# Token-list scatters in pairs, and the second-layer weight copies in other slabs, in a transformer layer with six experts

**Profiler page.** How to read it: one execution, slowest core, us unless ns; L and a number is a source line. 1 busy time by engine, 2 the same in 40 slices (tenths; PEclk the granted TensorE clock), 3 DMA queues, 4 the chain that set the end, 5 groups by cost and what they waited for, 6 DMA issues and landing times.

```text
span 1591.8 us, 22563 instructions; the slowest of 8 cores (1560.7 to 1591.8 us)
## 1 busy us (share of the span) xinstructions
PE 1489.3 (94%) x7425; PEld 677.4 (43%) x7425; DVE 586.8 (37%) x1328; ACT 425.0 (27%) x580; POOL 614.8 (39%) x646
## 2 busy tenths in 40 slices
PE   5999999899999999989898799999999999999995
PEld 1443344344444444443343344444444444444442
DVE  3777777644455445433522112222212222211100
ACT  2786355213222222210111122222122212122121
POOL 2114455301212221431113355555555455555451
PEclk9999999899999999999999899999999999999998
DMA  9996959995988989993669977799899997777994
GB/s 183 228 237 158 163 84 108 123 147 132 176 143 169 160 166 162 162 167 84 243 222 179 149 125 125 129 225 192 126 222 189 220 197 130 124 129 123 212 160 64
DMA packets 239809, 256.09 MB, mean 161 GB/s; under 512 B 177024, under 2 KB 177408, under 8 KB 236992
## 3 DMA queue, kind: packets, MB, share of 16 engines
q0 software_dynamic: 78576, 159.33, 59.5%
q1 hardware_dynamic: 161120, 95.33, 27.2%
HBM read 608.09 MB, written 100.14 MB: 445 GB/s over the span
## 4 chain that ended last, share of the span: by engine, by line
PE 83%; DMA 6%; DVE 4%; issue 3%; POOL 2%; another core or an unknown queue 1%; ACT 1%; DVEq 0%; SPq 0%; ACTq 0%; POOLq 0%
PE P L912 29%; PE P L938 14%; PE P L826 7%; PE P L838 7%; PE P L696 6%; PE P L879 6%; PE P L741 6%; PE P L671 4%; DMA wA<-ew_bf,ft 2%; PE P L725 1%; DMA xsA<-x 1%; DMA wq_sb<-wq 1%; DMA xr<-x 1%; PE TB L754 1%
## 5 line engine op out<-in xcount | busy, mean ns | idle before, releaser
L1304 DVE TENSOR_TENSOR hr<-sR,P 128x1024 bf16<-128x1024 f32 x69 | 84.3, 1221 | 575.4 <-PE P L912 556.7
L912 PE MATMUL P<-wA,gt 128*128 128x512 bf16 x832 | 185.4, 381 | 11.9 <-DMA wA<-ew_bf,ft 11.9
L1481 ACT ACTIVATE yb<-P,tw 128x1024 f32<-128x1024 f32 x69 | 76.9, 1114 | 396.5 <-PE P L938 371.8
L912 PE MATMUL P<-wC,gt 128*128 128x512 bf16 x736 | 162.6, 379 | 0.0
L572 POOL DMA_INDIRECT out<-yb,tidx x69 | 111.3, 1614 | 90.4 <-DMA out<-yb,tidx 46.4
L912 PE MATMUL P<-wB,gt 128*128 128x512 bf16 x640 | 143.2, 382 | 2.9 <-DMA wB<-ew_bf,ft 2.7
L838 PE MATMUL P<-xT,fc 128*128 128x512 bf16 x512 | 123.8, 384 | 8.2 <-DVE hb L1237 5.3
L912 PEld LDWEIGHTS P<-wA,gt 128*128 128x128 bf16 x832 | 81.6, 98 | 111.3 <-issue 14.6
L671 PE MATMUL P<-wq_sb,xT 128*128 128x512 bf16 x512 | 121.6, 393 | 5.1 <-DVE w L999 2.8
L826 PE MATMUL P<-xT,fc 128*128 128x512 bf16 x512 | 122.7, 383 | 2.9 <-ACT xT L1403 1.4
L1488 ACT ACTIVATE sR<-P 128x1024 f32<-128x1024 f32 x69 | 70.7, 1024 | 189.4 <-PE P L912 138.2
(11 more groups left out here) (187 smaller groups left out, 1851.1 us busy)
## 6 DMA issues: line engine op xcount, KB each, us to landing
ew_bf<-ew POOLq DMA_DIRECT2D x6, 4096.0 KB
xr<-x SPq DMA_DIRECT2D x32, 512.0 KB, 9.0
ew_bf<-ew POOLq DMA_DIRECT2D x6, 2048.0 KB
ln_rows<-ln SPq DMA_DIRECT2D x32, 256.0 KB, 5.2
xT<-xt POOLq DMA_DIRECT2D x7, 1024.0 KB, 36.6
xsA<-x SPq DMA_DIRECT2D x8, 512.0 KB, 18.3
xsC<-x SPq DMA_DIRECT2D x8, 512.0 KB, 17.2
xsD<-x SPq DMA_DIRECT2D x8, 512.0 KB, 14.5
```

What stands on the lines that cost most here:

```text
L912: ins = t.matmul(Pm[m][:, h*512:(h+1)*512], gt_v[n % 6][:, c, :], w13_v[k][:, m, c, h*512:(h+1)*512], start=(c == 0), stop=(c == NC_K - 1))
L1304: v.tensor_tensor(out=hr_b[n % 4][:], in0=sR[:], in1=Pm[1][:], op=OP.mult).then_inc(s_hrow, 1)
L1481: s_.activation(out=y_b[n % 3][:], in_=Pm[2][:], func=AF.Copy, scale=tw[:, i:i+1]).then_inc(s_yev, 1)
```

**Old kernel.**

| what | value |
|---|---|
| median of 3 runs | 1655.06 us (1605.4, 1655.06, 1825.86) |
| profiled execution | 1593.32 us |
| its span, slowest core | 1591.8 us (cores 1560.7 to 1591.8) |
| TensorE matmul busy | 1489.3 us (94%) |
| VectorE / ScalarE / GpSimd busy | 37% / 27% / 39% |
| chain that ended last | TensorE 83%, DMA 6%, VectorE 4% |

**Computes.**

```python
def attn(x, Wq, Wk, Wv, Wr):                  # per batch element
    query, key_, value = x @ Wq, x @ Wk, x @ Wv
    alpha = softmax(query * SCALE, axis=-1)
    global_query = sum(query * alpha, axis=1)
    p = global_query[:, None, :] * key_
    beta = softmax(p * SCALE, axis=-1)
    global_key = sum(p * beta, axis=1)
    return query + (global_key[:, None, :] * value) @ Wr

def ffn(x, ...):                              # 6 experts, top 2
    probs = sigmoid(x @ gate_w.T + gate_b)
    w, idx = top_k(probs, 2);  w = w / (sum(w) + 1e-08)
    y = sum over e of ge[:, e] * ((silu(x @ ew1[e].T) * (x @ ew3[e].T)) @ ew2[e].T)
    z = silu(x @ fc1.T) * (x @ fc2.T) @ fc3.T
    return y + z

x = x + attn(layernorm(x), ...)
x = x + ffn(layernorm(x), ...)
```

**Change tried.** The scatters are issued two at a time behind the scalings of tiles of slabs 0 to 5, the first 48 of them; of group 6, four follow the loop and four wait for the fourth output half of slab 5, and group 7 goes in a row as before. The six `copy2` were at tiles 0 to 2 of slabs 3 and 4, and are now at the places of `COPY2_AT`. `copy13` stays.

```diff
-        SCATTER_AT = {(0, 3): 0, (1, 3): 1, (2, 1): 2, (3, 1): 3, (4, 0): 4, (4, 3): 5,
-                      (5, 0): 6}
+        PAIRS_AT = [(0, 3), (0, 4), (1, 0), (1, 1), (1, 3), (1, 4), (2, 0), (2, 1),
+                    (2, 2), (2, 3), (2, 4), (3, 0), (3, 1), (3, 2), (3, 3), (3, 4),
+                    (4, 0), (4, 1), (4, 2), (4, 3), (4, 4), (4, 4), (5, 0), (5, 0)]
+        COPY2_AT = [(0, 3), (3, 0), (3, 2), (4, 0), (4, 2), (5, 0)]
...
-                def scatter(grp):
-                    g.wait_ge(s_pos, grp + 1)
-                    if grp == 0:
+                def scatter(lo, hi):
+                    g.wait_ge(s_pos, lo // 8 + 1)
+                    if lo == 0:
                         g.wait_ge(s_zst, 48)
-                    for c in range(8 * grp, 8 * grp + 8):
+                    for c in range(lo, hi):
                         g.indirect_dma_start(
...
                         if q == 0 and s < 3:
                             copy13(3 + s)
-                        if q < 3 and 3 <= s < 5:
-                            copy2(3 * (s - 3) + q)
-                        if (s, q) in SCATTER_AT:
-                            scatter(SCATTER_AT[s, q])
-                scatter(NSLAB - 1)
+                        for e, at in enumerate(COPY2_AT):
+                            if at == (s, q):
+                                copy2(e)
+                        for pair, at in enumerate(PAIRS_AT):
+                            if at == (s, q):
+                                scatter(2 * pair, 2 * pair + 2)
+                scatter(48, 52)
+                g.wait_ge(t_y, 8 * 5 + 4)
+                scatter(52, 56)
+                scatter(56, 64)
```

**Outcome.** Run time went up by 1.1%.

The kernel became slower by 1.1%: over twenty executions of each, the ratio to the kernel before is 1.0111, with a 95% interval of 1.0074 to 1.0148. The medians are 1609.95 us after and 1606.95 us before; both medians hold executions in which the cores of one die, or one core, ran disturbed and long, and the ratio and the times given for the experiments leave those out. The forecast was 8 us faster, in the middle of "no change"; the time came out on the other side.

A forecast was written before the change was run, and what follows sets the result against it. Matmuls were taken to bound the shared feed-forward stage. From about 1600 us, less 8 us for cut scatter bursts, with a few microseconds added for a disturbed median, it predicted 1596 us, 8 times in 10 between 1576 and 1660 us.

The forecast's parts named there:

- no change: Whole kernel: time within 2% of the kernel before, chance 0.77; faster by over 2% had 0.15, slower 0.08.
- TensorE bounds the slab phase: Shared feed-forward over eight slabs: matmuls bound the kernel, TensorE busy 54.99 of 63 us from 677 to 740 us.
- GpSimd's own issue time is not on the path: Scatters on GpSimd: about 1 us issue each, not needed until the list is read; only what they delay could count.
- The copies move the same bytes: Weight copies, one far earlier, one about 40 us later: same bytes, DMA engines nearly full in both places, nothing counted.
- The share of 0.86: Slab phase, 677 to 740 us: how busy the DMA engines were, beside TensorE at 54.99 of 63 us.
- A burst of eight scatters makes ScalarE late: Group 6 scatters: ScalarE evicts a transpose 8.18 us late; cutting bursts returns 12 us at best, two thirds taken, 8.
- The 9 us at one burst: Group 6 burst from 703.43 us: estimated cost through TensorE's 5.72 us wait and two slower groups of eight matmuls.
- the term of 8 us: Slab phase: gain taken for cutting the scatter bursts, two thirds of about 12 us at best.
- The strongest way to the other side: Last copy, in slab 5, holds up loads, row stores and first expert's weights; time about 1640 us; no separate chance given.

**Why the prediction was wrong.**

The forecast was 8 us faster, from fewer bursts of scatters, with nothing counted for the moved copies. The kernel became 1.1% slower.

**The main cause: the early weight copy makes GpSimd stand still for 27 to 39 us in the third slab, and a layer-norm scale waits behind it.** The traces show that at one fixed count of GpSimd's transfers it cannot issue the next one until the large first-layer copy issued shortly before has landed; it then goes on 0.7 to 0.9 us later, on all 13 cores where a trace has both the wait and the landing. The count is such that the 28th scatter of 128 rows hits it when no second-layer copy has been issued, and the 21st when one has. In the kernel before, only 24 scatters are issued before the next copies in slab 3, and the count is reached by a copy, at 591 us on core 0, when the first-layer copy has landed (at 586 us) and nothing is held. The change puts a copy into slab 0, so that the count is reached at the 21st scatter, at about 559 us, when the first-layer copy has another 27 to 39 us to go. The next `ln2_scale` is in the same instruction stream; ScalarE and TensorE wait for it in turn, TensorE for 5.2 to 17.7 us in one piece, and its granted clock over the 60 us around is 0.86 to 0.97, against 0.97 to 1.00 before. The slab phase, from the first matmul with `fc` to the first with expert weights, went from 448.0 to 462.3 us in the median of the eight cores. With the copies at their old places and the pairs kept, it took 448.8 us, and the kernel could not be told from the kernel before (ratio 1.003, interval 0.9967 to 1.0093). With the copies alone moved, it took 494.5 us, and the kernel was 3.1% slower (interval of the ratio 1.013 to 1.0496).

The Trainium skill, in "DMA: Bandwidth & Descriptors", section "SWDGE vs HWDGE vs iDMA", says that software on GpSimd appends a transfer's descriptors to rings which the DMA engines drain. Waits at a fixed count would fit GpSimd coming to one place in such a ring; no run here looked at the ring, and why GpSimd then waits for this copy, issued only three to eight scatters before, is not shown. The section "The descriptor swizzle" of the same page of the Trainium skill counts 9 write descriptors per engine for a transfer of 1 MiB to 128 partitions. If a scatter takes as many, 28 scatters would be 252 entries per engine and a second-layer copy about 63; this is an estimate from that page, and the traces show only the ratio of about seven to one.

**Point by point:**

- *TensorE bounds the slab phase, and GpSimd's own issue time is not on the path; what matters is what it delays.* Right, and it is how the loss came about: what was delayed was the scale of the next tile.
- *The copies move the same bytes, the DMA engines are nearly full in both places, so nothing is counted.* This is the step that failed. (The share of 0.86 was read in the later place alone; in the earlier one, 415 to 475 us on the same core, it was 0.93.) The bytes are not what costs: with the early copy kept but nothing issued on GpSimd between about 541 and 591 us, row loads took a median of 22.1 instead of 14.9 us to land on core 0, and TensorE was still busy 59.62 of 60 us there, in the stretch where the changed kernel had it busy 49.98 us. What matters is how many transfers have been issued when the large copy is in flight. Scatters of 4 KB in all, added in slab 1 with no copy moved, gave a wait of 24 to 28 us and a slab phase of 473.0 us.
- *A burst of eight scatters makes ScalarE late, worth 12 us at best, 8 us likely.* The delay was read rightly, its price was not. In the kernel before, ScalarE started more than 3 us late 22 times in the slab phase, always 9.4 to 13.3 us after a burst of eight had begun, and on cores 4 to 7 alone. With the pairs alone such waits fell from 42 to 64 us in all per core to 5 to 19 us, and these came behind the rows of eight that were left; in the changed kernel cores 4 to 7 had none. But most of that waiting is hidden: core 4 had 43.0 us of it and a slab phase of 446.9 us, where the cores without any took 446.1 to 448.1 us. The 9 us at one burst were read from core 7, the slowest, whose slab phase took 470.1 us; no other core lost as much. So the term of 8 us came out at nothing that the kernel's time shows (1.003 with the pairs alone). Why only cores 4 to 7 are late was not tested.
- *The strongest way to the other side: the last copy, now in slab 5, holds up loads, stores and the first weights, 1640 us.* The side was right, the mechanism was not for the slab phase: from 700 to 760 us TensorE was busy 57.3 to 58.1 us on every core of the kernel after. It was the first second-layer copy that did the harm there, not the last.

**What stays open.** The slab phase accounts for 14.3 of about 17.8 us. The expert phase, from the first expert matmul to the end, had a median over the cores of 757.6 us after and 749.9 us before. With the copies at the new places it was 762.2 and 762.4 us in two other kernels, with the old places 750.8 to 752.4 us in three. These are single profiled executions in which waits for expert weights vary from core to core, and what links the copies to them, the last copy among them, was not tested. The spans of the two profiled executions also hold a difference that is not the change's: four cores of the kernel before began the slab phase at 384 to 388 us, the others at 363 to 366 us, and all cores of the kernel after at 365 to 371 us.

**What to carry to other kernels.**

Before moving a large transfer on an engine that also does small work for others, count the transfers issued ahead of each point, not only the bytes: a large copy placed earlier can shift the point at which the engine must wait for an older one. Keep transfers and per-tile scalars of GpSimd apart in its stream where a large copy is in flight, or let the point of the wait fall where the copy has landed; in this kernel a gap in the issues was enough. And before a gain is priced from one row, look at the same stretch on the other cores, and at whether the wait is hidden there.

**What the runs showed of the hardware.**

- GpSimd's issue of a 1 KB scatter can take 23.6 to 48.2 us longer than its usual 1 us, with no semaphore of the program involved; the profile names it "issue". It ended 0.7 to 0.9 us after the landing of a copy issued 15 to 50 us before the wait began.
- The place is a count: the 28th scatter with four or eight tiny scatters added, the 21st with one second-layer copy (4 MB read, 2 MB written) ahead of it. It came with three, four, seven or eight scatters between the last large copy and the held one.
- On cores 4 to 7, and not on 0 to 3, a burst of eight scatters on GpSimd is followed by a late start of ScalarE: 22 times in the kernel before, by 3.1 to 12.4 us, 9.4 to 13.3 us after the burst began, with no releaser on the core.
- A TensorE that idles 13.4 us comes back slower: on core 4 of the kernel after, the first eight matmuls of 512 columns take 3.23 us and the next eight 1.73 us, as the chain of waits shows (start, us, what). The granted clock is 0.55 from 601.1 to 604.4 us, so nearly all of it at the lower of its two levels (1.2 GHz), and 1.00 (2.4 GHz) from 604.4 to 606.0 us.

```profile
600.18 1.01 PE TB L761 x8
601.19 3.23 PE P L833 x8
604.41 1.73 PE P L845 x8
```
